# Order of VectorE's work in two attention stages of a four-layer graph network, and the clamp of the softmax sums

### What does this kernel compute?

```
def gat_layer(x, W, att_src, att_dst, bias, src, dst, heads, out_ch, concat):
    n = x.shape[0]
    h = (x @ W.T).reshape(n, heads, out_ch)
    a_src = jnp.einsum('nhc,hc->nh', h, att_src)
    a_dst = jnp.einsum('nhc,hc->nh', h, att_dst)
    e = jax.nn.leaky_relu(a_src[src] + a_dst[dst], NEG_SLOPE)
    m = jax.ops.segment_max(e, dst, num_segments=n)
    ex = jnp.exp(e - m[dst])
    denom = jax.ops.segment_sum(ex, dst, num_segments=n)
    alpha = ex / (denom[dst] + EPS)
    out = jax.ops.segment_sum(alpha[:, :, None] * h[src], dst, num_segments=n)
    ...
    return out + bias

h = gat_layer(x, W1, att_src1, att_dst1, b1, src, dst, heads=8, out_ch=128, concat=True)
h = jax.nn.relu(h)
out = gat_layer(h, W2, att_src2, att_dst2, b2, src, dst, heads=1, out_ch=768, concat=True)
```

### What was edited?

In the stages t2a and t3a DVE's order in iteration u was `clamp`, `invert`, `finish` of unit u-1, then `upper` and `greatest` of unit u+2; now `upper` and `greatest` of u+2 come first. `clamp` is merged into `invert` and is kept only where there are no loop edges (t3a and t3b); in the other attention stages the reciprocal reads the sums directly.

```diff
@@ Attention.__init__ @@
+                self.loops = loops
+                self.per_unit = 1 if loops else 2
...
-            def clamp(self, v, u):
+            def invert(self, v, u):
                 v.wait_ge(self.expd, u + 1)
-                v.tensor_scalar(self.inv[:, u % 2:u % 2 + 1], self.denom[:, u:u + 1], 1e-37, None, ALU.max
-                                ).then_inc(self.inverted, 1)
-
-            def invert(self, v, u):
-                v.wait_ge(self.inverted, 2 * u + 1)
-                v.reciprocal(self.inv[:, u % 2:u % 2 + 1], self.inv[:, u % 2:u % 2 + 1]).then_inc(self.inverted, 1)
+                inv, of = self.inv[:, u % 2:u % 2 + 1], self.denom[:, u:u + 1]
+                if not self.loops:
+                    v.tensor_scalar(inv, of, 1e-37, None, ALU.max).then_inc(self.inverted, 1)
+                    v.wait_ge(self.inverted, 2 * u + 1)
+                    of = inv
+                v.reciprocal(inv, of).then_inc(self.inverted, 1)
 
             def finish(self, v, u):
                 h, i = divmod(u, T)
-                v.wait_ge(self.inverted, 2 * u + 2)
+                v.wait_ge(self.inverted, self.per_unit * (u + 1))
...
@@ gat_then_gat_in (t2a), and the same in gat_then_gat_in_turned (t3a) @@
                         for u in range(U):
                             n = u - LAST_HEAD
+                            att.upper(v, u + 2)
+                            att.greatest(v, u + 2)
                             if u:
-                                att.clamp(v, u - 1)
                                 att.invert(v, u - 1)
                                 att.finish(v, u - 1)
-                            att.upper(v, u + 2)
-                            att.greatest(v, u + 2)
```

More of the change, by code:

```diff
@@ L1410, in bass_gnn_kernel, with __init__ @@
         class Attention:
-            def __init__(self, ctx, name, H, C, scores, part_hi, part_lo, put, logc_rows, bias_d, ring, residual=None, fifths=2):
+            def __init__(self, ctx, name, H, C, scores, part_hi, part_lo, put, logc_rows, bias_d, ring, residual=None, fifths=2, loops=True):
                 self.H, self.C, self.U = H, C, H * T
@@ L2280, in chain @@
                                 return
-                            att.clamp(v, n)
                             att.invert(v, n)
@@ L2441, in _ @@
                             split(n - 1, 1)
-                        att.clamp(v, U - 1)
                         att.invert(v, U - 1)
@@ L2620, in _ @@
                             if s < U:
-                                att.clamp(v, s)
                                 att.invert(v, s)
@@ L2654, in gat_then_gat_in_turned @@
                 att = Attention(ctx, "t3a", H4, C4, sc4, feature_half(feat4, C4), None,
-                                lambda h, i, a, z_: out3[:, i, h * C4 + a:h * C4 + z_], bare_d, ins["L3_gnn_b1"], 3)
+                                lambda h, i, a, z_: out3[:, i, h * C4 + a:h * C4 + z_], bare_d, ins["L3_gnn_b1"], 3,
+                                loops=False)
                 banks = Banks("g8")
@@ L2788, in last_attention @@
                                 lambda k, h, a, z_: f_lo[:, k, a:z_], lambda h, i, a, z_: x[:, i, a:z_], bare_d,
-                                ins["L3_gnn_b2"], 4, residual=x)
+                                ins["L3_gnn_b2"], 4, residual=x, loops=False)
                 norm = RowNorm(ctx, "n4", x)
```

### What does the profiler show before the change?

The page is one execution under the profiler, slowest core; times in us unless marked ns, Lnnn a source line. Parts: engine busy times, 40 slices in busy tenths (PEclk is TensorE's granted clock), DMA queues, the critical chain, the costliest instruction groups (busy, mean ns, idle before and its releaser), DMA issues. The chain is left out here.

```text
span 2862.8 us, 41174 instructions
## 1 busy us (share of the span) xinstructions
PE 2429.1 (85%) x15637; PEld 1602.9 (56%) x15637; DVE 1665.6 (58%) x3170; ACT 1046.3 (37%) x1708; POOL 144.3 (5%) x106
## 2 busy tenths in 40 slices
PE   2799889895967999948987988986899888888988
PEld 1344334562433555525654658886766587777755
DVE  7776443435242777765338747765643378886367
ACT  3233210212122333322213425555533356665334
POOL 0000000100010000023310000000000000000000
PEclk7899989897989999978998999999899999999999
DMA  1101120303012100020022005414300245553031
GB/s 57 58 39 58 45 84 6 120 0 114 0 59 73 62 10 0 0 88 12 0 99 102 9 23 197 152 70 135 132 16 1 90 168 175 184 192 111 1 106 46
DMA packets 53884, 207.14 MB, mean 72 GB/s; under 512 B 6209, under 2 KB 8749, under 8 KB 53602
## 3 DMA queue, kind: packets, MB, share of 16 engines
q1 hardware_dynamic: 51634, 195.56, 19.1%
q0 software_dynamic: 2096, 9.47, 1.1%
HBM read 183.31 MB, written 21.70 MB: 72 GB/s over the span
## 5 line engine op out<-in xcount | busy, mean ns | idle before, releaser
L1493 PE MATMUL ps<-feat,t3a_pt_hi 128*128 128x128 f32 x1600 | 193.8, 277 | 0.0
L1493 PEld LDWEIGHTS ps<-feat,t3a_pt_hi 128*128 128x128 f32 x1600 | 187.4, 194 | 0.0
L391 PE MATMUL ps<-hot_src,hot_dst 128*128 128x512 f16 (+1 forms) x612 | 122.7, 352 | 46.9 <-DVE hot_src L283 46.9
L1474 PE MATMUL ps<-ident,t3a_logit 128*128 128x128 f32 x800 | 108.1, 284 | 62.0 <-ACT t3a_logit L1519 60.7
L1297 PE MATMUL ps<-slots,t1a_pt_hi 128*128 (+1 forms) x400 | 152.1, 380 | 0.0
L1298 PE MATMUL ps<-slots,t1a_pt_hi 128*128 (+1 forms) x400 | 152.1, 380 | 0.0
L1299 PE MATMUL ps<-slots,t1a_pt_lo 128*128 (+1 forms) x400 | 152.1, 380 | 0.0
L1493 PE MATMUL ps<-feat,t2a_pt_hi 128*128 128x192 f32 x800 | 138.5, 329 | 0.0
L1519 ACT ACTIVATE t3a_logit<-t3a_logit,t3a_peak 128x1280 f32<-128x1280 f32 x80 | 109.0, 1362 | 67.7 <-DVE t3a_peak L1567 66.2
L1474 PEld LDWEIGHTS ps<-ident,t3a_logit 128*128 128x128 f32 x800 | 89.4, 144 | 75.3 <-ACT t3a_logit L1519 75.1
L1534 ACT ACTIVATE t3a_pt_hi<-ps 128x512 f32<-128x512 f32 (+1 forms) x240 | 109.2, 527 | 60.0 <-PE ps L1474 59.3
(11 more groups left out here) (426 smaller groups left out, 5880.3 us busy)
## 6 DMA issues: line engine op xcount, KB each, us to landing
t3a_logc<-bare_d SPq DMA_DIRECT2D x80, 640.0 KB, 3.8
t2a_logc<-logc_d SPq DMA_DIRECT2D x40, 640.0 KB, 3.9
t2b_logc<-logc_d SPq DMA_DIRECT2D x20, 640.0 KB, 5.1
bare_d<-logs SPq DMA_DIRECT2D x10, 640.0 KB, 2.9
logc_d<-logs SPq DMA_DIRECT2D x10, 640.0 KB, 4.4
logc<-logc_d SPq DMA_DIRECT2D x10, 640.0 KB, 12.4
t1b_logc<-logc_d SPq DMA_DIRECT2D x10, 640.0 KB, 4.9
t3b_logc<-bare_d SPq DMA_DIRECT2D x10, 640.0 KB, 5.1
```

What stands on the lines that cost most here:

```text
L391: mm = pe.matmul(ps[:, a:z], hot_dst[:, k], hot_src[:, k, a:z], start=False, stop=False, skip_group_check=True)
L1474: mm = pe.transpose(ps[:, k * P:(k + 1) * P], self.logit[:, u % 2, k * P:(k + 1) * P], ident[:])
L1493: mm = pe.matmul(into, self.pt_hi[:, r, k], self.part_hi(k, h, a, z), start=first, stop=last)
```

### What were the times without the change?

| what | value |
|---|---|
| median of three runs | 2867.47 us |
| the profiled execution, its own time and its span | 2864.67 us, 2862.8 us |
| busy share of the span | PE 85%, DVE 58%, ACT 37% |
| `upper`, L1557, t3a, x80 | 1543 ns each |
| `greatest`, L1567, t3a, x80 | 1492 ns each |
| `clamp` L1582, `invert` L1587, t3a, x80 each | median 148 and 164 ns |
| `finish`, L1600, t3a x80, t2a x40 | median 351 and 418 ns |
| `exps`, L1519, t3a x80 | 1362 ns each |
| idle before `finish`, L1600, ended by PE's `sums` L1493 | 82.6 us, 87 times |

### Did it help?

New time over old: 0.9839, so faster.

The kernel takes 2821.82 us (median of 4 runs, 2818.0 to 2824.74) against 2866.76 us (4 runs of before, on the same chip): ratio 0.9839, 95% interval 0.9821 to 0.9857. The profiled execution took 2823.6 us, its span is 2821.6 us (before 2864.67 and 2862.8). The forecast was 2826 us, 2812 to 2843 us.

The account below looks back on a forecast made before the run. It took a loop through DVE to pace t3a's steady units, with PE nearer to full in t2a. Terms -36 - 11 - 5 + 12 - 3 = -43 us gave 2825 us; it predicted 2826 us, range 2812 to 2843 us.

Parts of the forecast that it names:

- The steady units of the 8-head stage (t3a): t3a, some 63 steady of 80 units: DVE paces a unit at 3.75 us instead of 4.33 us; 36 us less.
- the stages' first units: First units of the stages: about 1 us less.
- The forecast's other side: t3a: ACT and PE's own loop already holds steady units at 4.33 us; kernel about 2880 us; slower by over 0.2%: 0.03.
- The steady units of the 4-head stage (t2a): t2a: PE becomes the limit; 0.4 us less for each of some 26 units, 11 us.
- The loss in the 8-head stage's last head: t3a's last head: `finish` behind both passes ends some 1.6 us too late for PE in about 7 units; 12 us lost.
- The 4-head stage's last head: t2a's last head: PE waits for the split; reciprocal and `finish` leave that loop, about 0.6 us x 8 = 5 us less.
- The clamps of the other stages: Clamps dropped in the stages other than t3a: 2 us less at most.

### Why was the prediction right?

**The main cause is the new order of VectorE in the two stages.** With the order alone and every clamp kept, the kernel took 2823.73 us, 0.9853 of the time before; with the clamps dropped alone it took 2872.76 us, 1.0018 of it. Before, VectorE did the finish of a row first, and the finish waited for TensorE's sums, while the two passes that feed the next exponential, transpose and sums stood behind it in the queue. With the passes first, that wait lies under 3.1 us of work: in the 8-head stage the finish waited 50 times for the sums before, 38.7 us in all, and not once after.

**The steady units of the 8-head stage (t3a): right, and in size.** The forecast was that VectorE, freed of the wait, takes 3.75 us a unit instead of 4.33 us, 36 us in all, beside 1 us in the stages' first units. Measured: 3.76 us a unit, and 37.1 us less in the stretch before the last head's finished rows are split for the next projection. The wait of 1.18 us in every second unit, from which the forecast worked, is that of one stretch; further on the finish waited 0.39 and 0.82 us in turn, at the same 4.32 us a unit on average. That VectorE alone sets this pace is shown, too: with 72 of the stage's 80 clamps dropped as well, a unit took 3.56 us and the kernel 2809.4 us, 12.4 us less than with the change. The forecast's other side, a loop between ScalarE and TensorE that already holds these units at 4.33 us, is thereby excluded.

**The steady units of the 4-head stage (t2a): right in kind, the term too small.** The forecast was that TensorE becomes the limit and each of some 26 units loses 0.4 us (10.4 us, put at 11). TensorE did become it (115 of 115 us busy), but the transposes begin 4.34 us apart instead of 4.92 and 4.81, about 0.5 us less, and three heads of ten units stand ahead of the last one. The stretch lost 16.1 us, and 15.1 us with the order alone. The idle times read from the rows ahead of TensorE's transposes, 0.25 and 0.36 us, were too short, because they hang on the end of the matmuls, which the profile models. The rows show it: the sums listed as 3.42 us are followed by the next transposes 3.25 us after they began (1782.40 to 1785.65), where before they were 3.77 us apart (1793.51 to 1797.28), and that difference is 0.52 us. The Trainium skill, in "Perfetto Trace Analysis", section "Summary: the profiler window per engine type", calls the end that is shown for a TensorE instruction an estimate. This trace agrees with that: the end shown for the sums lies 0.17 us behind the start of the next transposes.

**The loss in the 8-head stage's last head: right.** There TensorE is nearly full and transposes each finished row. The forecast was that `finish`, now behind both passes, ends about 1.6 us late in about 7 units (11.2 us, put at 12). Measured: TensorE waited 7 times, 10.6 us in all by its matmuls and 12.1 by its weight loads (once, 1.6 us, before), a unit took 13.66 instead of 12.02 us, and the last head 10.4 us more. With the old order put back in this last head alone, the period was 12.02 us again, the stage 8.8 us shorter and the kernel at 2815.32 us, 6.5 us below the change.

**The 4-head stage's last head: right in kind, the term a little too large.** The forecast was that TensorE waits there for the split of the finished rows, and that the reciprocal and the finish leave the loop that runs through it, 0.6 us in 8 units, 5 us. TensorE's transposes of these rows waited 9.0 us for the split before and 1.5 us after (matmuls and weight loads together). The order alone gave 3.4 us: a unit took 7.38 instead of 7.95 us, so the 0.6 us held and the 8 units did not. With the clamps dropped as well the last head was 4.4 us shorter.

**The clamps of the other stages: about as forecast; the two-head stage was not in the forecast.** The clamps were to give 2 us at most, beside 1 us in the first units, which no run separates. In the 4-head stage the clamps' part is 2.1 us in one trace (223.9 us with them, 221.8 without, both in the new order), where the same code scatters by 1.6 us. The stage ahead of it (t1b) did not move (229.4 and 229.3 us). The two-head stage (t2b) behind it took 6.2 us more in the profiled executions, for which the forecast had no term. Its own clamp does not account for that: with that clamp put back the stage still took 320.6 us, and with it alone dropped from the kernel before the stage took 317.1 us instead of 313.7 and the whole 1.0004 of the time (0.9994 to 1.0014). The extra time goes along with TensorE's granted clock in the stage's first 90 us, 0.83 after against 0.88 before.

The sum of the forecast, 43 us less, compares with 45 us by the medians and 41.2 us by the two spans. By the spans the two reordered stages gave some 7 us more than forecast, most of it in the 4-head stage's steady units, and the clamps and the two-head stage some 8 us less. These two misses cancel, so that the sum came so close is in part luck; the range and the direction do not rest on it.

**Left open:** why the kernel with the clamps dropped alone came out slower by 0.18% (interval 0.02% to 0.34%) when it does less work. Its runs spread over 20 us, those of before beside them over 11 us, and in its trace the clock of the two-head stage's first 90 us is 0.78. The runs' clocks say what goes along with it: TensorE's mean granted clock over a whole run was 0.926 to 0.935 (median 0.929) in these runs and 0.930 to 0.937 (median 0.934) in those of before beside them, and at a like clock it is not slower (four runs at 0.929 to 0.930 took 2870.25 to 2876.53 us, three of the kernel before at these clocks 2873.05 to 2878.93 us). Whether the changed pace of earlier stages lowers the clock, or it was chance, is not settled.

### What carries over to other kernels?

On an engine that takes its instructions in order, put the work that feeds the longest loop through the other engines ahead of the work that must wait for them; the row to look for is a short instruction with a wait that another engine ends, and behind it one whose own inputs have long been ready. Check the same order again where the stage changes its limit: here it gained 37 us in the steady units of the 8-head stage and lost 10 us in its last head, where the finished row itself was what a full TensorE needed next. And a removed instruction is worth its time only where its engine sets the pace: the same small clamp brought nothing in the steady units of the 4-head stage while `finish` waited in the old order, and 0.2 us for each one dropped in the 8-head stage once VectorE was the limit.

### What did the runs show of the hardware?

A stage's time moved along with TensorE's clock as much as with some parts of the change. At the start of the two-head stage TensorE is idle for some 9 us (9.00 us in the timeline before, 9.48 after) until the first exponential is done, and the granted clock falls to 0.50, the 1.2 GHz level. From there, stretches of 5 us show 0.76, 0.50, 0.72 and then 1.00 before the change, and 0.50 three times, then 0.86, 0.82, 0.84, 0.85, 0.81 and then 1.00 after it; a value between 0.50 and 1.00 is the mean of a stretch. The 20 matmuls of the stage's first sums took 2.74 us before and 4.21 us after, where those that followed at 1.00 before took 2.37 us. After the change the stage's transposes are listed at up to 477 ns each, with a median of 273 ns. The same code of this stage took from 317.1 to 322.5 us in the five traces without its clamp, with a granted clock of 0.85 to 0.78 in its first 90 us. The Trainium skill's "TensorE: Matmul & The Clock Gate", section "What's actually happening", describes the lower level as the default that activity lifts; the low clock behind the idle start agrees with that.
